# Attention loop of a macaron block on one core: a 256-column filler matmul in every unit, and the maxima issued ahead of the exponentials' scores

## The diff under test

A helper `hold` waits for the free pair of banks and issues one bf16 matmul of 256 columns over the full array into it. In the loop, the filler and the two maxima of a unit are issued ahead of the two `exp_mm` of that unit; before, the maxima came behind them. Ahead of the loop stand 10 fillers of 512 columns, and in each of the first units, which have no value products yet, 3 more.

```diff
+LAST_FILL = 10
+LAG_FILL = 3
...
+            def hold(n):
+
+                pe.wait_ge(a_free, n - 1)
+                t.matmul(ps[:, A0 + 2 * (n % 2), 0:2 * P], identb[:, :], ones[:, :].bitcast(BF16), start=True, stop=True)
...
             for n in range(18, LEAD_FIRST):
                 maximum(n)
+            warm(LAST_FILL, PO)
             lead = LEAD_FIRST
             for g in range(NG):
                 for k in range(B_STEP):
                     n = g * B_STEP + k
+                    skip = lead > LEAD and n // 2 % LEAD_STEP == LEAD_STEP - 1
+                    if k % 2 == 0 and not skip and n + 2 * lead < 2 * UNITS:
+                        hold(n // 2 + lead)
+                        max_mm(n + 2 * lead)
+                        max_mm(n + 1 + 2 * lead)
                     exp_mm(g, k)
-                    if k % 2 and lead > LEAD and n // 2 % LEAD_STEP == LEAD_STEP - 1:
+                    if k % 2 and skip:
                         lead -= 1
-                    elif k % 2 and n + 2 * lead < 2 * UNITS:
-                        max_mm(n - 1 + 2 * lead)
-                        max_mm(n + 2 * lead)
                     if n < WIDE_FROM:
                         if k % 2 and n // 2 >= PV_LAG:
                             pv_tile(n // 2 - PV_LAG)
+                        elif k % 2:
+                            warm(LAG_FILL, PO)
                     elif k % 4 == 1 and n > WIDE_FROM + 1:
                         pv_tile(n // 2 - PV_LAG - 2)
                         pv_tile(n // 2 - PV_LAG - 1)
```

## What the kernel has to compute

```python
x = x + 0.5 * ffn(layernorm(x))        # 128 -> 512, exact gelu, layernorm, 512 -> 128, ternary weights
x = x + attn(layernorm(x))
x = x + 0.5 * ffn(layernorm(x))

def attn(x):                           # b = 1, s = 2048, NH = 16, HD = 8
    q, k, v = proj(wq, bq), proj(wk, bk), proj(wv, bv)
    q = q * cos + rotate_half(q) * sin
    k = k * cos + rotate_half(k) * sin
    scores = einsum('bhqd,bhkd->bhqk', q, k) / sqrt(HD)
    out = einsum('bhqk,bhkd->bhqd', softmax(scores), v)
    return out.transpose(0, 2, 1, 3).reshape(b, s, 128) @ wo.T + bo
```

## The kernel as it stood

| | before |
|---|---|
| time of the profiled execution | 1066.36 us |
| its span | 1064.5 us |
| mean granted clock of TensorE, share of full speed | 0.582 |
| PE busy | 1038.2 us (98%) |
| DVE busy | 729.7 us (69%) |
| ACT busy | 624.0 us (59%) |
| L1172 ACT, exponential of 128x512, x1024 | mean 597 ns |
| chain of waits: PE | 93% of the span (L1382 48%, L1367 34%) |

### One profiled run, no edit

How to read it: one execution, slowest core, us unless ns; L and a number is a source line. 1 busy time by engine, 2 the same in 40 slices (tenths; PEclk the granted TensorE clock), 3 DMA queues, 4 the chain that set the end, 5 groups by cost and what they waited for, 6 DMA issues and landing times.

```text
span 1064.5 us, 17380 instructions
## 1 busy us (share of the span) xinstructions
PE 1038.2 (98%) x6779; PEld 348.9 (33%) x6783; DVE 729.7 (69%) x871; ACT 624.0 (59%) x1173; POOL 256.9 (24%) x488
## 2 busy tenths in 40 slices
PE   7999999999999999999999999999999999999996
PEld 4653222222222222222223222223222232323455
DVE  6999877767676767667676767576666767666444
ACT  4432566666665656666565656565665656565763
POOL 3463332332221213121111111121111111121421
PEclk9999655555555555555555555555555555555798
DMA  5021000000000101100000000000000000000001
GB/s 164 11 70 44 2 3 3 22 15 15 8 23 16 18 22 18 28 2 3 3 3 4 2 3 3 13 3 3 2 2 3 4 4 5 14 4 3 4 4 40
DMA packets 23570, 16.31 MB, mean 15 GB/s; under 512 B 13256, under 2 KB 20424, under 8 KB 23224
## 3 DMA queue, kind: packets, MB, share of 16 engines
q1 hardware_dynamic: 10992, 11.49, 3.9%
q0 software_dynamic: 10016, 3.06, 1.6%
q10 hardware_dynamic: 2480, 0.66, 0.3%
HBM read 9.44 MB, written 4.03 MB: 13 GB/s over the span
## 4 chain that ended last, share of the span: by engine, by line
PE 93%; DVE 4%; issue 1%; ACT 1%; DMA 1%; POOL 0%; SPq 0%; DVEq 0%; POOLq 0%; ACTq 0%
PE ps L1382 48%; PE ps L1367 34%; PE ps L1345 3%; PE ps L1218 2%; DVE mh L900 2%; PE ps L1277 2%; PE ps L1294 1%; PE ps L1397 1%; PE ps L1284 0%; DMA X<-in_L_attn_x_dram 0%; PE ps L1229 0%; PE ps L1207 0%; ACT ring L1049 0%; PE ps L1303 0%; DVE xn L723 0%
## 5 line engine op out<-in xcount | busy, mean ns | idle before, releaser
L900 DVE TENSOR_REDUCE mh<-ps 128x2 f32<-128x1024 f32 x512 | 626.2, 1225 | 278.9 <-PE ps L1345 278.6
L1172 ACT ACTIVATE ring<-ps 128x512 f32<-128x512 f32 x1024 | 554.9, 597 | 340.3 <-PE ps L1367 340.0
L1382 PE MATMUL ps<-ring,Vx 128*32 128x256 f32 x4096 | 540.7, 623 | 0.8 <-ACT outT L1180 0.8
L1367 PE MATMUL ps<-QT,KT 26*128 26x512 f32 x1024 | 398.5, 776 | 0.7 <-DMA QT<-mrow 0.5
L1345 PE MATMUL ps<-KT,QT 24*128 24x512 f32 x1024 | 383.8, 748 | 1.7 <-DVE mh L900 1.0
L1367 PEld LDWEIGHTS ps<-QT,KT 26*128 26x128 f32 x1024 | 143.7, 278 | 403.0 <-ACT ring L1172 376.9
L1382 PEld LDWEIGHTS ps<-ring,Vx 128*32 128x32 f32 x4096 | 103.4, 139 | 235.1 <-issue 207.6
L1345 PEld LDWEIGHTS ps<-KT,QT 24*128 24x128 f32 x1024 | 145.8, 282 | 14.5 <-issue 10.8
L647 POOL DMA_DIRECT2D rope<-outT x80 | 43.0, 542 | 300.9 <-ACT outT L1180 286.1
L636 POOL DMA_DIRECT2D QT<-mrow x128 | 71.1, 560 | 93.0 <-DVE mrow L917 87.3
L626 POOL TENSOR_TENSOR mp<-zeros,top 128x8 fp32r<-128x8 f32 x32 | 6.3, 198 | 315.4 <-DVE top L908 315.4
(11 more groups left out here) (121 smaller groups left out, 328.2 us busy)
## 6 DMA issues: line engine op xcount, KB each, us to landing
rope<-rope_tables SPq DMA_DIRECT2D x2, 1024.0 KB, 6.8
QT<-mrow SPq DMA_DIRECT2D x128, 1.0 KB
QT<-mrow POOLq DMA_DIRECT2D x128, 1.0 KB, 1.6
q_bounce<-XB SPq DMA_DIRECT2D x3, 512.0 KB, 2.7
part_bounce<-parts SPq DMA_DIRECT2D x5, 256.0 KB, 3.0
rope<-outT POOLq DMA_DIRECT2D x80, 8.0 KB, 1.7
rope<-outT SPq DMA_DIRECT2D x80, 8.0 KB
QT<-q_bounce SPq DMA_DIRECT2D x18, 64.0 KB
```

The costliest lines, as they stand in the source:

```text
L900: v.tensor_reduce(mh[:, g % 2, :, q, kb], ps[:, bank:bank + 2, :], AX.X, ALU.max)\
L1172: a.activation(ring[:, n % PRING, :], ps[:, exp_bank(n), :], ACT.Exp, scale=SCALE).then_inc(p_ready, 1)
L1367: t.matmul(ps[:, exp_bank(n), :], KT[rows, quad, kt * P:(kt + 1) * P], QT[rows, quad, c * CS:(c + 1) * CS], start=True, stop=True).then_in ...
L1382: mm = t.matmul(ps[r:r + 32, PO, 0:QH], Vx[:, kt, col:col + 32], ring[:, (2 * n + h) % PRING, half * QH:(half + 1) * QH], start=(kt == 0), ...
```

## Expected

TensorE at clock 0.50 bounds the loop; at 1.00, VectorE's 1.225 us a unit would, taken as 1.28 us. 1067 less 224 (units) less 12 (tail) plus 3 (fillers) gives 834 us, range 800 to 905.

## On the chip

Run time went down by 25.1%.

The kernel with the change took 799.97 us (median of 2 runs, 799.78 to 800.16), the kernel before 1067.41 us; the ratio is 0.7494, with a 95% interval of 0.7434 to 0.7555. The profiled execution has a span of 797.9 us and a mean granted clock of 0.996; before it was 0.582.

What follows compares the result with a forecast made beforehand.

Steps and rivals of the forecast that it cites:

- The clock holds: In the loop: with the stretch bridged and a filler in each unit, TensorE's clock holds at 1.00 instead of 0.50.
- three rows: Profile windows: clock fell at about 112.4 us without fillers or value products, never rose in the loop, stayed 1.00 at 1004-1008 us.
- the stretch from 1004 to 1008 us: Value products and exponentials' scores, no filler: clock stayed at 1.00 though TensorE idled, so value products appear to count.
- The prediction's main risk: Loop: clock falls anyway, each of 487 units pays 0.2 us for its filler, about 1165 us; chance of slower 0.20.
- What a unit needs at full clock: Loop unit on TensorE: half of 1.74, 0.87 us, plus filler, 1.00 us; with imperfect overlap and other work, 1.28 us taken.
- 0.13 us for the filler: Each loop unit: 256 columns take about 0.13 us, from 1024 such columns taking 0.54 us.
- VectorE bind at 1.225 us: Loop: TensorE's 1.00 us a unit falls below VectorE's 1.225 us, so VectorE becomes the bound.
- the saving of 0.46 us: Loop: 0.46 us saved in each of 487 units with maxima, 224 us.
- the tail: Tail that ran at clock 0.50: about 12 us saved.
- The 3 us added for fillers: Fillers of the change: about 3 us added to the kernel's time.

## Review

### Why the direction was right, and where the sum was off

The main cause of the outcome is TensorE's clock. The kernel before ran its attention loop at a granted clock of 0.50 (1.2 GHz), the kernel after at 1.00 (2.4 GHz), and the fillers that bridge the start of the loop (10 ahead of it and 3 in each of its first two units) are what kept it: with these fillers alone added to the kernel before, in the old order and with no filler in a unit, it took 752.4 us at full clock (ratio to the kernel before 0.7052). With the new order and none of the new fillers it took 1068.8 us, at half clock. The rest of the change costs time: taking out the filler of every unit brought the changed kernel from 800.0 to 751.1 us.

- **The clock holds.** The prediction argued from three rows that the clock fell in a stretch with neither fillers nor value products, and that value products help to hold it. That held, though one of its grounds was weaker than it looked: the stretch from 1004 to 1008 us of the kernel before, taken as value products and scores alone, also had four matmuls of 128 columns over all 128 rows (at 1006.34 us). What shows it is the change without the fillers of the units: the clock stayed at 1.00 through the loop, on value products and scores alone; with neither bridge nor unit fillers it fell as the loop began. Whether thin matmuls or TensorE's idle time in that stretch (0.58 of the 2 us from 108 to 110 us of the kernel before) cost the clock, no run separates, since the fillers remove both. The prediction's main risk, a fall in the loop and 1165 us, was seen in no run. The nearest to it was the change without its bridge, which lost the clock for 58 us and took 821.3 us. That risk was also priced too low: at half clock the filler added 0.33 us to a unit, not 0.2.
- **What a unit needs at full clock.** The prediction took half of the 1.74 us and 0.13 us for the filler, 1.00 us on TensorE, and let VectorE bind at 1.225 us. Both terms were off. Without the filler TensorE needs 1.00 us (0.43 for the four score matmuls and 0.57 for the value products, by the starts), not 0.87, and the filler takes 0.21 us, not 0.13: together 1.22 us, so TensorE was still the bound. And VectorE's 1.225 us is the length of a record, not the time until the next reduction can start; with no filler in the unit it took one every 1.13 us. The two errors met at almost the same number, 1.22 us, and that is luck: the time of the kernel after gave no sign of them. Only the change without the unit's filler did, at 751.1 us.
- **The size.** 834 us was forecast, with a lower end of 800; 799.97 was measured. The step that failed is the saving of 0.46 us (1.74 less 1.28) in each of 487 units, 224 us. Measured from the starts it was 262.1 us: a mean of 1.80 us before (874.7 / 487) and 1.26 us after (612.6 / 487), 0.54 us each. About 27 of the missing 38 us lie in the unit before, 11 in the unit after. The forecast took the kernel before at the 1.74 us of one plain unit, while 69 of its units took about 2.16 us, those whose maxima and exponentials share rows of the array. The other way, the tail gave back 4.8 us and not 12: only the 12 us from 984.5 to about 996.4 us of it had run at 0.50, so no more than half of them could be won. The 3 us added for fillers cost 0.3 us ahead of the loop, since TensorE had waited there before. With the mean over the whole loop in place of 1.74 us, and nothing else changed, the forecast's sum gives about 807 us.
- **The order.** The prediction gave it no term of its own and did not see that it guards the filler. With all fillers but the maxima behind the exponentials' scores the kernel took 989.0 us at full clock: the filler then stood between the two kinds of scores, a unit took 1.65 us, and 189 of the 267 us of gain were gone. With the filler ahead of both kinds and the maxima still last it took 807.0 us, 7 of them lost before the loop. So the unit's filler is harmless to the overlap only at the edge of the four score matmuls.

The Trainium skill, on the page "TensorE: Matmul & The Clock Gate" (Part 1), says the clock has two states, follows how busy TensorE has been and is lost in idle time. This case's traces agree that there are two levels, and differ on the rest: TensorE was busy for 100.00 of the 100 us from 200 to 300 us of the kernel before, at 0.50. Idle time alone does not sort the losses either: the kernel before kept its clock behind 2 us with TensorE busy for 1.54 of them (96 to 98 us), and with the new order and no new filler it was lost at about 108.5 us, behind 2 us with 1.72 (106 to 108 us). The same page (Part 3) says that matmuls on different 32-row strips run at the same time. The traces agree: four score matmuls took 0.44 us on separate rows, and 0.67 us where they shared them.

### What to carry to other kernels

If TensorE looks fully busy and its granted clock is 0.50, find the stretch in which the clock fell, and fill that stretch; try the fillers one place at a time, since one in the steady loop may cost more than it holds (49 us here). Never put a matmul over the full array between small matmuls that run side by side on different rows (189 us here). Take the time of a unit as a mean between its first and last start in the loop, and the capacity of an engine from starts in a stretch where it has no gap, not from the length of one record.

### What was not expected of the hardware

- A clock once lost was not regained by work that would have held it. Value products and scores held 1.00 all through the loop when it began at 1.00, and did not lift it from 0.50 in 870 us of the same loop. Behind the loop of the kernel before, where matmuls over all 128 rows and columns came among them (from 987.38 us on), it was back at about 996.4 us. With a 256-column filler in each unit it came back after 58 us, in one execution.
- The clock can fall under fillers too: in one execution it fell at about 99.4 us, while units with two 512-column fillers each ran; in the other seven traces it stayed at 1.00 there, in the same code. Why is open.
- The 10 fillers of 512 columns took 2.17 us (107.95 to 110.12 us of the trace after), 0.217 us each, but one of 256 columns within a unit holds TensorE for 0.21 us. Half the columns cost as much. That this is the switch from and to matmuls of another shape is only argued; no run isolates it.
- Two score matmuls hold TensorE for 0.43 us, and so do four on separate rows.
